# Attention in sets of four heads, group by group, with zero matmuls ahead of the first inputs

## The diff under test

Attention goes through four sets of four heads, with 16 steps in each set; a step is one head of one group, and all four heads of a group come before the next group. Only group 0 is taken through all the norms before attention begins. The running sums, the second layernorm and the transposes of groups 1 to 3 are put between the steps of the first set. The values (two heads at a time) fall on even steps, the output projection on odd steps. In the last set the second norm and the routing of groups 0 and 1 are put between the steps. The decay product is done in split fp32r instead of float32, with `x` loaded ahead of the context, and 28 matmuls on a zeroed piece of `hT` are issued first on TensorE. The rest of the diff follows from this: buffers are shared anew, and the host packs the attention weights by sets of four heads.

```diff
-PAIRS = H // 2
-STEPS = 2 * G
+QUADS, HQ = 4, 4
+STEPS = G * HQ
+VISITS = STEPS // 2
+WARM = 28
...
+            load_group(x_in, xT, ld_xT, 0)
             load_group(ctx_sb, ctxT, ld_ctx, 0)
...
             def attend_decay(g):
 
-                pe.wait_ge(ld_xT[g], 16)
-                for t in range(TG * g, TG * (g + 1)):
-                    ps = PREP_PS[g][t % TG // 2][:, cols(t % 2, D)]
+                pe.wait_ge(x_lo, g + 1)
+                for half in range(2):
+                    for part in range(2):
+                        nc.tensor.matmul(PREP_PS[g][half][:], ones[:], bias_part[part][:].rearrange("o r n -> o (r n)"),
+                                         start=part == 0, stop=False, skip_group_check=True)
+                    for t in range(TG * g + 2 * half, TG * g + 2 * half + 2):
+                        mm = split_matmul(PREP_PS[g][half][:, cols(t % 2, D)],
+                                          [(lambda a, c=c: x_part[a][:, c, cols(t)], lambda m, c=c: w_part[m][:, c, :])
+                                           for c in range(KD)], first=False, last=True, skip_group_check=True)
+                    mm.then_inc(xw_done, 1)
...
-            pe.wait_ge(w_ready, KD)
-            pe.wait_ge(ld_small, 16 * 2)
+            pe.wait_ge(warm_ready, 1)
+            for _ in range(WARM):
+                nc.tensor.matmul(bank[7][:], hT[0][:, 0, 0:P], hT[0][:, 0, 0:N], start=True, stop=True)
+            pe.wait_ge(w_lo, KD)
             pe.wait_ge(bias_ready, 3)
             attend_decay(0)
             attend_decay(1)
-            turn_sums(0)
+            pe.wait_ge(ld_small, 16 * 2)
+            pe.wait_ge(x1_ready, TG)
+            for half in range(2):
+                turn_sums(0, half, PREP_PS[0][half])
             attend_decay(2)
-            turn_sums(1)
             attend_decay(3)
-            for g in range(2, G):
-                turn_input(g - 2)
-                turn_sums(g)
-            turn_input(G - 2)
+            pe.wait_ge(xn_ready, TG)
+            for c in range(KD):
+                turn_normed(0, c, PREP_PS[0][c])
...
+                if ahead and h == 1:
+                    pe.wait_ge(x_scanned, 2 * g + 3)
+                    turn_sums(g + 1, 1, R_PS)
+                if ahead and h == 3:
+                    pe.wait_ge(h_lo, KD * (g + 1) + 1)
+                    turn_normed(g + 1, 1, R_PS)
                 if not first or j >= 1:
                     pe.wait_ge(k_sbuf, n)
                 project(j, 1, K_PS).then_inc(k_done, 1)
-                if j + 1 == AHEAD:
-                    project(AHEAD, 0, R_PS).then_inc(q_done, 1)
-                if j < 2 and not first:
-                    project_out(i - 1, j + 2)
-                if 1 <= j <= G:
-                    if j == 1:
-                        pe.wait_ge(v_ready, i + 1)
-                    values(i, j - 1, first)
-                if j >= 6:
-                    if j == 6:
-                        pe.wait_ge(o_ready, i + 1)
-                    project_out(i, j - 6)
+                if last:
+                    route_middle(j)
+                if h % 2 == 0:
+                    values(i, j, first)
+                elif not first or j >= 3:
+                    project_out(i, j)
...
+                if ahead and h == 0:
+                    if g == 0:
+                        pe.wait_ge(x1_ready, TG * G)
+                    turn_sums(g + 1, 0, R_PS)
+                if ahead and h == 2:
+                    pe.wait_ge(xn_ready, TG * (g + 2))
+                    pe.wait_ge(x_scanned, 2 * g + 4)
+                    turn_normed(g + 1, 0, R_PS)
...
+            nc.gpsimd.memset(hT[0][:, 0, 0:N].bitcast(F32), 0.0).then_inc(warm_ready, 1)
...
             decay_weights()
-            for g in range(G - 1):
-                running_sums(g)
-
-            for t in range(G + 3):
-                if 3 <= t:
-                    second_scale(t - 3)
-                if 4 <= t:
-                    for c in range(KD):
-                        low(0, t - 4, c, PREP_PS[t - 4][c])
-                if 2 <= t < G + 2:
-                    second_sum(t - 2)
-                if 1 <= t < G + 1:
-                    first_scale(t - 1)
-                if t < G:
-                    first_sum(t)
-                if t == 0:
-                    running_sums(G - 1)
+            for half in range(2):
+                running_sums(0, half)
+            first_sum(0)
+            running_sums(1, 0)
+            first_scale(0)
+            first_sum(1)
+            for half in range(2):
+                second_sum(0, half, PREP_PS[0][half])
+            second_moments(0)
+            first_scale(1)
+            first_sum(2)
+            second_scale(0)
+            running_sums(1, 1)
+            first_scale(2)
+            for c in range(KD):
+                low(0, 0, c, PREP_PS[0][c])
+            first_sum(3)
+            first_scale(3)
...
+                if ahead and h == 3:
+                    low(0, g + 1, 0, R_PS)
                 if not first or j >= 1:
                     row_bias(n - 1)
+                if ahead and h == 1:
+                    second_sum(g + 1, 0, R_PS)
                 if not first or j >= 2:
-                    split_outputs(n - 2, (j - 2) % STEPS)
+                    split_outputs(n - 2, j)
                 if not first or j >= 1:
                     inverse_sum(n - 1)
+                if ahead and h == 2:
+                    second_scale(g + 1)
                 dve.wait_ge(k_done, n + 1)
                 nc.vector.tensor_copy(kT[:], K_PS[:]).then_inc(k_sbuf, 1)
...
+                if ahead and h == 1:
+                    second_sum(g + 1, 1, R_PS)
+                    second_moments(g + 1)
+                if ahead and h == 3:
+                    low(0, g + 1, 1, R_PS)
+                if first and g < 2 and h in (0, 2):
+                    running_sums(g + 2, h // 2)
```

More of the change, by code:

```diff
@@ L23 @@
 JB = 5
-JB_EARLY = 3
 BODIES = CT // JB
@@ L94, in decoder_layer @@
             ones = sb("ones", [1, P], F32R, first)
             dv = sb("dv", [P, 2], at=first)
[L97 to L129, removed]
+        with ExitStack() as late:
+            raw_m = sb("raw_m", [P, JB, WT], at=late)
+            wm = [sb("wm_hi", [P, JB, WT], F32R, late), sb("wm_lo", [P, JB, WT], F32R, late)]
+            with ExitStack() as second:
+                v_sb = sb("v_sb", [P, 2, TG, 2 * HD], at=second)
+                qT = sb("qT", [P, N], at=second)
+                kT = sb("kT", [P, N], at=second)
+                pT = sb("pT", [P, N], at=second)
+                oT = [sb("oT_hi", [P, 2, N], F32R, second), sb("oT_lo", [P, 2, N], F32R, second)]
+                prob = sb("prob", [P, TG, S], at=second)
+                rowmax = sb("rowmax", [P, TG], at=second)
+                nbias = sb("nbias", [P, TG], at=second)
+                rowsum = sb("rowsum", [P, TG], at=second)
+                rinv = sb("rinv", [P, TG], at=second)
+            with ExitStack() as third:
+                hh = [sb("hh_hi", [P, 2, N], F32R, third), sb("hh_lo", [P, 2, N], F32R, third)]
+                weight = [sb(f"weight{r}", [P, N], at=third) for r in range(RING)]
@@ L178, in rows_bcast, with qk_parts, v_parts, o_parts @@
             return ap.rearrange("(o n) -> o n", o=1).to_broadcast([rows, N])
[L180 to L188, removed]
+        def qk_parts(h):
+            return raw_qk[:, h], [w[:, h] for w in w_qk]
+        def v_parts(p):
+            return raw_v[:, p], [w[:, p] for w in w_v]
+        def o_parts(p):
+            return raw_o[:, p], [w[:, p] for w in w_o]
+        WEIGHTS = 2 * HQ
+        QK_AT, V_AT, O_AT = (0, 2, 3, 5), (1, 4), (6, 7)
         block = ctx.enter_context(nc.Block())
-        LAST = PAIRS * STEPS
+        LAST = QUADS * STEPS
         MLAST = BODIES * MSTEPS
@@ L246, in _ @@
+            load_group(x_in, xT, ld_xT, 3)
+            load_group(ctx_sb, ctxT, ld_ctx, 1)
             sp.dma_start(mask[:], mask_in).then_inc(ld_small, 16)
[L247 to L253, removed]
@@ L267, in _ @@
-            sp.dma_start(raw_m[:], w_moe[0]).then_inc(ld_moe, 16)
+            load_qk(0, 2)
+            load_v(0, 1)
+            load_qk(0, 3)
+            load_o(0, 0)
+            load_o(0, 1)
+            load_group(ctx_sb, ctxT, ld_ctx, 2)
+            load_group(ctx_sb, ctxT, ld_ctx, 3)
             sp.dma_start(gate_raw[:], gateT).then_inc(ld_gate, 16)
-            with sp.Fori(0, PAIRS - 1) as i:
+            with sp.Fori(0, QUADS - 1) as i:
                 sp.wait_ge(qk_ready[0], i + 1)
@@ L271, in _ @@
                 load_qk(i + 1, 0)
[L272 to L277, removed]
+                sp.wait_ge(v_ready[0], i + 1)
+                load_v(i + 1, 0)
+                for h in (1, 2):
+                    sp.wait_ge(qk_ready[h], i + 1)
+                    load_qk(i + 1, h)
+                sp.wait_ge(v_ready[1], i + 1)
@@ L278, in load_weights @@
+                load_v(i + 1, 1)
```

(231 more changed lines are left out.)

473 lines of the change are left out of this document (241 added, 232 removed).

## What the kernel has to compute

```python
x = _layernorm(x + _L0_attn_ref(x, ...))           # x @ (Wr + Wc) + bias, two decay matrices 256 x 256
x = _layernorm(x + _L0_xattn_ref(x, ctx, ctx, d))  # x * (running sum r = d * r + ctx * ctx along the sequence)
x = _layernorm(x + _L0_ffn_ref(x, ...))            # the block below

h = rmsnorm(x, ln1_w)
q, k, v = h @ wq, h @ wk, h @ wv                   # 16 heads of 128
scores = einsum(q, k) / sqrt(128), causal
x = x + (softmax(scores) @ v) @ wo
h = rmsnorm(x, ln2_w)
probs = softmax(h @ gate_w.T); top 6 of 16 experts, normed to cw
routed = einsum(silu(h @ eg_w) * (h @ eu_w), ed_w, cw)   # 16 experts, 176 wide
shared = silu(h @ sg_w.T) * (h @ su_w.T) @ sd_w.T        # 352 wide
out = x + routed + shared
```

## Baseline

| what | value |
|---|---|
| time, median of 3 runs | 1023.77 us (1023.76 to 1028.58) |
| the profiled execution's own time | 1023.15 us |
| its span in the trace | 1021.4 us |
| TensorE matmul (PE) busy | 985.5 us, 96% |
| VectorE (DVE) busy | 606.2 us, 59% |
| ScalarE (ACT) busy | 410.9 us, 40% |
| GpSimd (POOL) busy | 165.3 us, 16% |
| mean granted TensorE clock | 0.992 |

### Its profile

How to read it: one execution, slowest core, us unless ns; L and a number is a source line. 1 busy time by engine, 2 the same in 40 slices (tenths; PEclk the granted TensorE clock), 3 DMA queues, 4 the chain that set the end, 5 groups by cost and what they waited for, 6 DMA issues and landing times.

```text
span 1021.4 us, 16952 instructions
## 1 busy us (share of the span) xinstructions
PE 985.5 (96%) x6232; PEld 873.9 (86%) x6232; DVE 606.2 (59%) x1729; ACT 410.9 (40%) x1060; POOL 165.3 (16%) x136
## 2 busy tenths in 40 slices
PE   5969999999999999999999999999999999999996
PEld 3658999999999999999999888888888888888875
DVE  5665655556565565665656666565555555555566
ACT  2377533343342424434345555432242243233233
POOL 0002212122121221212113220120030020011000
PEclk9979999999999999999999999999999999999998
DMA  8000000000000000000000020141132124124112
GB/s 303 22 11 16 16 22 21 11 21 11 20 21 10 21 21 10 21 10 10 1 2 1 23 99 23 43 140 63 63 117 83 62 62 143 63 64 142 62 42 94
DMA packets 25036, 50.78 MB, mean 50 GB/s; under 512 B 4193, under 2 KB 6626, under 8 KB 24226
## 3 DMA queue, kind: packets, MB, share of 16 engines
q1 hardware_dynamic: 24994, 50.24, 15.1%
HBM read 47.99 MB, written 2.23 MB: 49 GB/s over the span
## 4 chain that ended last, share of the span: by engine, by line
PE 90%; DVE 6%; ACT 2%; issue 1%; DMA 0%; SPq 0%; POOL 0%; DVEq 0%; ACTq 0%
PE bank L320 72%; PE bank L388 6%; PE bank L469 5%; PE bank L395 3%; PE bank L333 2%; DVE stats L901 1%; PE bank L335 1%; DVE hid L1135 1%; DVE hh_lo L1139 1%; DVE gated L1125 1%; ACT hh_hi L765 1%; DMA w_row<-in_aw 0%; DVE hT_lo L958 0%; DVE xs L944 0%; PE bank L352 0%
## 5 line engine op out<-in xcount | busy, mean ns | idle before, releaser
L662 ACT ACTIVATE prob<-prob,nbias 128x128 f32<-128x128 f32 x256 | 99.7, 391 | 190.3 <-DVE nbias L1007 190.2
L320 PE MATMUL bank<-hT_hi,wm_hi 128*128 128x512 f32 x400 | 158.7, 397 | 1.1 <-ACT silu L751 1.1
L320 PE MATMUL bank<-hT_lo,wm_hi 128*128 128x512 f32 x400 | 157.5, 394 | 0.0
L320 PE MATMUL bank<-hT_hi,wm_lo 128*128 128x512 f32 x400 | 157.4, 393 | 0.0
L765 ACT ACTIVATE hh_hi<-hid 128x512 fp32r<-128x512 f32 x88 | 55.6, 631 | 205.9 <-DVE hid L1135 205.9
L817 POOL TENSOR_TENSOR prob<-prob,rinv 128x512 f32<-128x512 f32 x64 | 66.7, 1042 | 383.3 <-DVE rinv L1019 383.3
L1125 DVE TENSOR_TENSOR gated<-bank,silu 128x512 f32<-128x512 f32 x100 | 68.9, 689 | 91.0 <-PE bank L320 79.1
L320 PE MATMUL bank<-wm_hi,hh_hi 128*128 128x256 f32 x400 | 114.1, 285 | 3.5 <-DVE hh_lo L1139 3.4
L320 PE MATMUL bank<-wm_hi,hh_lo 128*128 128x256 f32 x400 | 112.9, 282 | 0.0
L320 PE MATMUL bank<-wm_lo,hh_hi 128*128 128x256 f32 x400 | 112.7, 282 | 0.0
L320 PE MATMUL bank<-hT_hi,w_qk_hi 128*128 128x512 f32 x256 | 111.1, 434 | 0.0
(11 more groups left out here) (137 smaller groups left out, 2155.4 us busy)
## 6 DMA issues: line engine op xcount, KB each, us to landing
raw_m<-in_w_moe SPq DMA_DIRECT2D x6, 1920.0 KB, 8.5
weight<-cw_rows SPq DMA_DIRECT2D x80, 128.0 KB, 3.0
raw_qk<-in_w_att SPq DMA_DIRECT2D x16, 256.0 KB, 3.1
weight<-cw_rows SPq DMA_DIRECT2D x16, 224.0 KB, 3.0
weight<-cw_rows SPq DMA_DIRECT2D x16, 192.0 KB, 2.9
weight<-cw_rows SPq DMA_DIRECT2D x16, 160.0 KB, 2.7
ctx_sb<-in_ctxT SPq DMA_DIRECT2D x4, 512.0 KB, 8.1
xT_sb<-in_xT SPq DMA_DIRECT2D x4, 512.0 KB, 8.6
```

What stands on the lines that cost most here:

```text
L320: mm = nc.tensor.matmul(out_ap, stat(a), mov(b), start=first and n == 0, stop=last and n == total - 1, **kw)
L662: ins = nc.scalar.activation(prob[:, b, :], prob[:, b, :], ACT.Exp, bias=nbias[:, b:b + 1], scale=SCALE, accum_out=rowsum[:, b:b + 1])
```

## A guess before measuring

TensorE was taken to bound the kernel; 19 us from the start, less 6.6 for transposes and 3 for waits, gave 9.4, with about 1 more 10.5 us: 1013 us forecast, range 1004 to 1020 us.

## Measured

Slower: a run takes 2.4% more time than it did.

| kernel | median (runs) | ratio to the kernel before, 95% interval | span of the profiled execution |
|---|---|---|---|
| before | 1026.17 us (4) | 1 | 1021.4 us |
| changed | 1051.95 us (4) | 1.0239 [1.0184, 1.0294] | 1047.6 us |

A forecast was written before the change was run, and what follows sets the result against it.

The forecast's parts named there:

- the steady part and the expert part: Steady attention and the experts: attention has the same matmuls in the set-of-four order, so both should keep their time.
- an overfull VectorE in the first set: First twelve steps: norm work makes each wait about 2 us, adding 24 us instead of 3, 1034 us; chance of slower 0.07.
- The earlier start: Before attention: only one group normed instead of four, so the first projection comes at 41 us instead of 60, 19 us.
- The price of the deferred norms: Inside the first set: 48 deferred transposes give back 6.6 us, and waits there some 3 us.
- The zero matmuls: Inside TensorE's first wait: they should cost nothing, and the faster matmul rate may come sooner.
- the 10.5 us of gain: Whole kernel: net 9.4 us from start and first set, with about 1 us more from the remaining start.
- the remainder that was forecast: Rest of the start, beyond the earlier first projection: about 1 us more gain.

## Review

### Why the prediction was wrong

- **The missing term: the second norm and the routing inside the last set.** The forecast said that the steady part and the expert part keep their time and that all that can move lies in the first 80 us. The steady steps did keep theirs within 2.8 us. But the change also puts the second norm and the routing of two groups, and part of the norm of a third, between the steps of the last set, and the forecast gave that no price. This is the main cause of the slowdown: with this work put back to where it stood before (one group behind the last step, the others between the expert steps), and everything else of the change kept, the kernel takes 1023.74 us instead of 1051.95 (0.997 against 1.024 of the kernel before), and the last set 124.59 us instead of 147.99.
- **How it costs.** Each engine's instructions ran in the order of its stream, and TensorE has 0.7 us of work (three projections) at the head of a step before it needs VectorE's copy of the transposed probabilities. VectorE stood 5.0, 7.0 and 7.0 us before the three variances of the second norm, with that copy behind them. The variance waits for ScalarE's squares, and these stood behind ScalarE's copies of what TensorE makes in the same step: the values, and twice the routing's logits. In all TensorE was idle for 20.9 us between 480 and 600 us (0.07 us in the kernel before). Behind four of the waits the granted clock fell to 0.50 (1.2 GHz), for 17.1 us in all, and TensorE was busy for 13.9 us of these; half of the 13.9, an estimate of 7 us, is what the slow clock cost. The two together make 27.9 us, about what was lost from step 47 on (22.6 + 5.2 us). Only moving the three variance instructions one step on took 8.9 us off the span (12.0 us off the median); only holding back a GpSimd addition took 6.9 us off (8.0 us); both took 16.9 us off and gave 1032.96 us. The 9.2 us between that and 1023.74 us were not split further.
- **Not for lack of VectorE time.** The forecast named an overfull VectorE in the first set as the way to a slower kernel, at 24 us and 1034 us. The time came out slower, but not that way: the first set cost 12.2 us, and between 480 and 600 us, where most was lost, VectorE was busy for 69.0 of 120 us, less than the 77.1 us of the kernel before. The longest single wait, 5.3 us behind the last step, was for a run of VectorE's own work, and that work was slow beside GpSimd's additions: with the additions held back the wait was gone.
- **The earlier start: about right.** The first projection was forecast at 41 us instead of 60, 19 us earlier. It came at 44.9 us instead of 64.5, 19.6 us earlier; the difference was right, both times were some 4 us too early. Step 0's `qT` copy began only 16.5 us earlier; ScalarE had a layernorm and the squares of two context groups ahead of it in its stream, from 48.3 to 52.1 us.
- **The price of the deferred norms: too low.** 6.6 us for 48 transposes and 3 us of waits were forecast, 12.2 us came. TensorE's gaps from 53 to 160 us add up to 7.3 us; the 48 transposes, at 0.44 us for four in most places of the chain of waits, make 5.3 us. So the waits were the term that was too small.
- **The zero matmuls.** They cost nothing that can be measured, as forecast, and brought nothing: 28 of them ended at 10.0 us, the first real matmul came at 13.6 us, and the granted clock was 0.50 from 12.4 to 26.0 us. Without them the kernel took 1048.87 us, with 46 of them 1050.59 us. Even the full rate for the first half of the decay product is worth nothing there, since group 0 waits for VectorE: its running sums end at 22.5 us with 28 as with 46. Three of their eight scans took some 2.5 us each instead of 0.4, beside GpSimd's work on `x`; no run moved that work.
- **What is left of the rest.** Start, first set and a 2.8 us loss in the middle sum to -1.5 us (-16.5 + 12.2 + 2.8) against the 10.5 us of gain that were forecast. The 9 us between them are 3.5 at the start (20 with the remainder that was forecast), 2.6 in the first set and 2.8 in the middle. With the routing out of the last set the measured ratio, 0.9968 [0.9934, 1.0002], does not rule out zero.

### What to carry to other kernels

Where TensorE is full and the other engines have time to spare, that room alone does not make work between its steps free. Ask for every inserted instruction what it waits for, and which regular instruction of the same engine stands behind it. A wait that can't be over before the next regular copy is due belongs behind that copy. And price every stage that a diff touches before calling one of them unchanged.

### What the runs showed of the hardware

- **VectorE and GpSimd get in each other's way.** VectorE operations on four elements per partition took 1.04 to 1.23 us beside a GpSimd addition and 0.16 to 0.17 us without it. Each of four in a row ended within 0.03 us after the GpSimd instruction beside it, while a VectorE reciprocal of the same size, beside the same additions, kept its 0.18 us. It costs at the start too: one VectorE operation on 128 x 128 took 3.63 us at 8.69 us, and eight scans took 9.05 us from 13.47 us while GpSimd made the low parts of `x` (three of them 2.5 us each, the others 0.4); before, 24 such scans took 7.67 us. The Trainium skill, page "GPSIMD Engine Reference", section Specifications, says that GpSimd shares its SBUF interfaces with VectorE and that they contend where a VectorE instruction has two SBUF inputs or runs in a 2-port mode. The trace agrees for the two-input multiplications above, 1.04 to 1.21 us instead of 0.16.
- **A granted clock of 1.00 can stand for a stretch without a record.** In the kernel before the decay product ran at half its later rate until 38 us with 1.00 beside it, as the forecast noted, and the same happened in the changed kernel without the zero matmuls: 15 records in the 4 us from 16 us on and 15 in the 2 us from 30 us, both at 1.00. But the first record of the granted clock in these two traces begins at 38.50 and at 29.74 us, just where the rate doubles; for the time ahead of it the view prints 1.00. With the 28 zero matmuls the records begin at 5.55 us, and the 4 us from 16 us on, with 16 matmul records, stand at 0.50. The same matmuls of the decay product follow one another every 213 ns at a recorded 0.50, every 120 ns at a recorded 1.00, and every 213 ns in the stretch without a record. So the early matmuls went at the pace of 1.2 GHz.
- **The longer loop has a gap at its turn.** In the changed kernel TensorE stood idle from 306.2 to 308.4 us (2.19 us), at the head of the second pass through the loop of 16 steps, where it waited for nothing that the profile shows, and its granted clock then fell to 0.50. The step there took 11.1 us and the next 8.6 us, the others around them 7.8 us; that is more than the 2.8 us lost in the middle. The kernel before, with 8 steps in its loop, has no such gap. The cause was not tried.
